# Masks, subtractions and filler products in the first slots of a fused attention and feed-forward kernel

### What does this kernel compute?

```python
x = x + jnp.tanh(g_xattn[0]) * xattn(layernorm(x), ctx_512, ctx_512, q_norm_w, k_norm_w, w_out)
x = x + jnp.tanh(g_ffn[0]) * ffn(layernorm(x), W0, bias0, W1, bias1)
...
def xattn(q, k, v, q_norm_w, k_norm_w, w_out):   # 16 sequences of 128 tokens, 16 heads of 32, 4 groups of keys
    q, k = rope(rms_norm(q, q_norm_w)), rope(rms_norm(k, k_norm_w))
    scores = jnp.where(causal, einsum(q, k) * scale, -1e+30)
    return (softmax(scores) @ v) @ w_out.T
...
def ffn(x, W0, bias0, W1, bias1):                # 512 -> 2048 -> 512
    D = gelu(x.astype(float16) @ W0.T + bias0).astype(float16)
    return (D @ W1.T + bias1).astype(float16)
```

### Which lines change?

In slots 0 to 4 `copy_mixed(s - 1)` moves behind the third group of masks. Of the first five subtractions of W0, which all stood at the end of slot 0, one stays there, three go to the ends of slots 1 to 3, and the fifth joins three others in slot 5. In the SyncE queue the loads of sequences 6 to 9 come ahead of all stores of W0. The filler product ahead of the transposes of groups 2 and 3 is gone, and ten filler products stand between `scores(0)` and slot 0's loop body.

```diff
-W0_SUBS = {0: range(0, 5), 5: range(5, 8)}
+W0_SUBS = {0: (0,), 1: (1,), 2: (2,), 3: (3,), 5: range(4, 8)}
...
             load(5)
-            for f in range(5):
-                store_w0(f)
             for f in range(12, FC):
                 load_w0(f)
-            for f in range(5, SPLIT_EARLY):
-                load(f + 1)
+            for s in range(6, X_RING):
+                load(s)
+            for f in range(SPLIT_EARLY):
                 store_w0(f)
-            load(9)
...
-                mask_and_max(s, (0, 1))
+                mask_and_max(s, (0, 1, 2))
                 if s:
                     copy_mixed(s - 1)
-                mask_and_max(s, (2, 3))
+                mask_and_max(s, (3,))
                 invert(s, 0)
...
                         else:
                             pe.wait_ge(probs_copied[g - 2], s + 1)
-                            keep_busy(bank, 1)
...
             scores(0)
             pe.wait_ge(rope_made, 1)
+            keep_busy(ps_ffn[0], 10)
             for s in range(EARLY):
```

### What does the profiler show before the change?

The page is one execution under the profiler, slowest core; times in us unless marked ns, Lnnn a source line. Parts: engine busy times, 40 slices in busy tenths (PEclk is TensorE's granted clock), DMA queues, the critical chain, the costliest instruction groups (busy, mean ns, idle before and its releaser), DMA issues.

```text
span 414.2 us, 7026 instructions
## 1 busy us (share of the span) xinstructions
PE 394.9 (95%) x2244; PEld 283.1 (68%) x2244; DVE 252.7 (61%) x953; ACT 221.7 (54%) x677; POOL 167.7 (40%) x172
## 2 busy tenths in 40 slices
PE   8489998999999999999999999999999999999995
PEld 3355555576766868677676867677686867888884
DVE  5898889998799673765837373775726323222121
ACT  2788888959677260957746260956756201333000
POOL 4668984744955272452727072451704000000000
PEclk9889999999999999999999999999999999999999
DMA  6995000389570211446460210356460000782001
GB/s 178 338 366 163 2 3 0 104 305 408 171 278 2 71 45 59 159 157 200 151 206 2 68 48 25 107 169 208 130 228 0 25 27 25 248 298 89 27 25 51
DMA packets 28211, 53.50 MB, mean 129 GB/s; under 512 B 3088, under 2 KB 13456, under 8 KB 28048
## 3 DMA queue, kind: packets, MB, share of 16 engines
q1 hardware_dynamic: 27456, 52.97, 38.2%
q10 hardware_dynamic: 720, 0.10, 0.1%
HBM read 40.48 MB, written 12.58 MB: 128 GB/s over the span
## 4 chain that ended last, share of the span: by engine, by line
PE 61%; ACT 11%; POOL 11%; DVE 8%; issue 5%; DMA 3%; SPq 0%; POOLq 0%; ACTq 0%; DVEq 0%
PE bank L947 29%; PE bank L927 18%; PE bank L890 5%; ACT probs L451 4%; PE bank L844 4%; POOL probs L373 3%; ACT L485 2%; POOL probs_odd L373 2%; DVE w_split L662 2%; ACT probs L448 2%; PE bank L878 2%; DMA ctx_ring<-in_ctx 2%; POOL qk_sin L364 2%; POOL qk_cos L361 1%; PE bank L862 1%
## 5 line engine op out<-in xcount | busy, mean ns | idle before, releaser
L947 PE MATMUL bank<-w_split,hidden 128*128 128x512 f32 x512 | 129.3, 405 | 0.0
L947 PEld LDWEIGHTS bank<-w_split,hidden 128*128 128x128 f32 x512 | 94.5, 188 | 28.7 <-issue 8.1
L927 PE MATMUL bank<-x_t,w_ring 128*128 128x512 f32 x384 | 93.1, 397 | 0.4
L927 PEld LDWEIGHTS bank<-x_t,w_ring 128*128 128x128 f32 x384 | 71.2, 188 | 21.5 <-issue 5.3
L481 ACT ACTIVATE hidden<-bank,bias 128x512 f16<-128x512 f32 x64 | 43.9, 686 | 60.9 <-PE bank L927 55.5
L451 ACT ACTIVATE probs<-probs,minus_max 128x128 f32<-128x128 f32 x176 | 67.9, 388 | 13.7 <-DVE minus_max L590 13.7
L373 POOL TENSOR_TENSOR probs<-probs,inv_sum 128x512 f32<-128x512 f32 x54 | 61.3, 1156 | 30.1 <-DVE inv_sum L613 30.1
L685 DVE CAST hidden<-hidden 128x512 fp32r<-128x512 f16 x64 | 33.9, 536 | 49.5 <-ACT hidden L481 49.5
L890 PE MATMUL bank<-w_out,mixed_t 128*128 128x512 f32 x128 | 58.5, 599 | 4.3 <-DVE mixed_t L636 4.1
L361 POOL TENSOR_TENSOR qk_cos<-qk_normed,rope_cos 128x640 f32<-128x640 f32 x15 | 23.3, 1553 | 89.2 <-DVE qk_normed L579 89.2
L590 DVE CUSTOM_DVE_ANT_0 probs<-bank,causal 128x128 f32<-128x128 f32 x224 | 49.1, 284 | 8.5 <-PE bank L862 8.5
(11 more groups left out here) (76 smaller groups left out, 455.5 us busy)
## 6 DMA issues: line engine op xcount, KB each, us to landing
w_ring<-w_split_out SPq DMA_DIRECT2D x48, 512.0 KB, 4.2
w_raw<-in_w_t SPq DMA_DIRECT2D x32, 256.0 KB, 5.1
w_split_out<-w_split SPq DMA_DIRECT2D x16, 512.0 KB, 5.4
x_ring<-in_x SPq DMA_DIRECT2D x16, 256.0 KB, 3.3
out<-x_ring SPq DMA_DIRECT2D x16, 256.0 KB, 2.0
ctx_ring<-in_ctx SPq DMA_DIRECT2D x16, 64.0 KB, 3.4
w_out<-in_w_out_t SPq DMA_DIRECT2D x1, 1024.0 KB, 7.9
norm_w<-in_q_norm_w SPq DMA_DIRECT2D x1, 256.0 KB, 3.5
```

Source lines behind the costliest of these rows:

```text
L927: last = nc.tensor.matmul(ps_ffn[f % 2][:, :], halves[:, cols], x_t[:, k, :], start=(k == 0 and half == 0), stop=(k == KC - 1 and half == 1))
L947: last = nc.tensor.matmul(ps_ffn[t % 2][:, :], hidden[:, f, t * P:(t + 1) * P], w_split[:, f, half * D:(half + 1) * D], start=(f == 0 and ...
```

### How fast was the old version?

| what | value |
|---|---|
| time, median of 3 (lowest to highest) | 416.44 us (415.73 to 416.47) |
| profiled execution: time, span | 416.25 us, 414.2 us |
| busy: PE, DVE, ACT, POOL | 394.9, 252.7, 221.7, 167.7 us |
| 0 to 12 us: PE busy, granted clock, DMA share | 10.09 us, 1.00, 0.69 |
| 12 to 24 us | 6.30 us, 0.72, 1.09 |
| 24 to 36 us | 10.74 us, 1.00, 1.05 |
| 36 to 48 us | 11.08 us, 1.00, 0.03 |
| 48 to 60 us | 11.08 us, 1.00, 0.01 |
| 60 to 72 us | 10.63 us, 1.00, 0.00 |
| 72 to 84 us | 11.33 us, 1.00, 0.36 |
| filler products of `keep_busy` (L825) | 36 instructions, 23.8 to 70.2 us |

### Did it help?

About level: a run takes 0.38% less time than it did.

The changed kernel took 414.69 us (median; 414.06 to 415.28) against 416.44 us, a ratio of 0.9962 with a 95% interval of 0.9948 to 0.9976. Measured again in a later series it took 414.83 us, ratio 0.9958 (0.9943 to 0.9972). So it is faster by 1.7 us; the forecast of 414.1 us was 0.6 us too low, and its range holds the time. The profiled execution took 415.08 us with a span of 413.0 us.

What follows compares the result with a forecast made beforehand. Until about 73 us a ring through GpSimd, TensorE, ScalarE and VectorE sets the slots; then TensorE is nearly always busy, so an earlier feed-forward start reaches the end. 416.4 - 1.8 - 0.7 + 0.2 = 414.1 us, range 412.6 to 415.9.

Steps and rivals of the forecast that it cites:

- Slot 0 to 1: With one subtraction left in slot 0, VectorE is free at about 22.5 us; GpSimd's slot 1 scaling starts 1.8 us earlier.
- Slots 2 to 4: Third mask group fills VectorE's wait for TensorE, reciprocal about 0.4 us earlier, moved subtractions mostly in slack: 0.7 us won.
- The ten fillers: In slot 0's pause of 4.86 us they take 4.35 us; clock stays up, slot 1's scores take 1.17, not 1.94 us.
- The fillers dropped from the slots: In slots 1 to 4, they ended just before their transposes could start, so dropping them gives nothing.
- Slot 5: A fourth subtraction costs 0.65 us or more, against a load wait of 0.40 us that goes: 0.2 us lost.
- The rival: Without fillers in slots 1 to 4 TensorE's clock halves, some 1.5 us a slot, about 419 us; chance of slower 0.07.

### Why was the prediction right, and where it was not?

**The main cause.** Slot 1 starts 1.8 us earlier. VectorE's masks of slot 1 begin at 23.96 instead of 26.53 us, GpSimd's first scaling at 28.97 instead of 30.77 us, and the first feed-forward product at 70.36 instead of 72.66 us. The spread subtractions are needed for it and are not enough. Spread subtractions and earlier loads without the rest took 416.91 us, as long as the kernel before (ratio 1.0001). With the five subtractions put back into slot 0, all else as changed, it was 417.24 us, with the ten fillers taken out 416.83 us in the series in which the changed kernel took 414.83, and with the mask order undone 415.64 us, which is still faster than before. VectorE has to be free early, and TensorE must be at its full clock to deliver; the third mask group ahead of a copy that waits for TensorE is worth another 0.8 us at the first feed-forward product. The fillers and the mask order were not tried alone, nor was the order of the loads.

**Slot 0 to 1, forecast 1.8 us: measured 1.80 us.** The time was right by a route that was partly wrong. The forecast had VectorE ready at about 22.5 us; it was ready at 23.96, since normalising slot 2's input took 1.26 and 1.06 us beside GpSimd's scaling instead of 0.53 and 0.27. It cost nothing, because the exponentials began only at 25.48 us, behind the copies of the transposed probabilities. Putting a second subtraction into slot 0 moved the first feed-forward product by 0.2 us only, which shows that slack.

**Slots 2 to 4, forecast 0.7 us: almost nothing reached slot 5.** The mechanism, reciprocals held by the exponentials and no longer by the masks, is there: in slot 3 the reciprocal waits 0.48 us for the exponentials, and with the old order the first feed-forward product came 0.8 us later, at 71.18 us. GpSimd's first scalings did come earlier, by 1.80, 2.02, 2.06 and 2.11 us in slots 1 to 4. But this is the term that was sized worst. The subtraction put into the slot lengthens the later pair of scalings from 2.32 to 2.48 us, and TensorE, which transposes behind that pair, did not follow: it starts its projection in slot 4 only 1.83 us earlier (60.84 against 62.67), VectorE waits 0.40 us for that projection, and scales that slot's last probabilities 1.84 us earlier (66.62 against 68.46). So 0.04 us came on top of the 1.80. With the old order the lead shrinks over these slots, from 1.52 us at slot 1's scaling (29.25 us) to 1.01 us at VectorE's scaling in slot 4 (67.45 us): the new order keeps the lead and adds nothing. The forecast had the moved subtractions mostly in slack; the longer scalings show that they are not, though how much of the shrinking is theirs was not measured by itself.

**The ten fillers.** "Fit in the pause, so that the clock should not fall" held: 4.58 us in a pause of 4.86, granted clock 1.00. The forecast priced them at the 0.8 us of the scores alone. Without them the slots were 0.05 to 0.5 us later, but 2.0 us were missing in the time. The rest goes from slot 7 on, which the forecast did not look at: in the two profiled executions without them GpSimd's sixth cast of W1 came 1.0 and 1.6 us later, TensorE paused 2.60 and 2.38 us ahead of slot 7's scores, and behind the first of these pauses the clock fell to half. With that cast moved to slot 6, taking the fillers out changed 413.50 to 414.06 us only.

**The fillers dropped from the slots, forecast to give nothing.** The reason given, that each ended just before its transposes could start, holds in slots 2 and 3, where in the kernel before the last transposes follow GpSimd's scaling by 0.06 and 0.05 us. It fails in slot 4. There the scaling is VectorE's, from 68.46 to 69.75 us, and TensorE works off fillers (L825) between the transposes. The timeline of TensorE before, and after:

```profile
68.99 0.70 PE L825 MATMUL bank<-rope_cos,ident 128*128 128x256 f32 x2
69.53 0.60 PE L844 MATMUL bank<-ident,probs 128*128 128x128 f32 x4
69.96 0.60 PE L825 MATMUL bank<-rope_cos,ident 128*128 128x256 f32 x2
70.40 0.60 PE L844 MATMUL bank<-ident,probs 128*128 128x128 f32 x4
70.83 0.61 PE L902 MATMUL bank<-ident,x_normed 128*128 128x128 f16 x8
```

```profile
67.46 1.23 PE L841 MATMUL bank<-ident,probs 128*128 128x128 f32 x8 [0.40 <-DVE probs L627]
68.53 0.61 PE L899 MATMUL bank<-ident,x_normed 128*128 128x128 f16 x8
```

From the start of VectorE's scaling to the first feed-forward product it is 4.20 and 4.21 us in the two profiled kernels with these fillers, and 3.73 or 3.74 us in the nine without. So dropping them gave TensorE 0.46 us, which is how 1.84 became 2.30. It was no gain in the end: from the first feed-forward product to the third it is 8.59 and 8.60 us with the fillers and 9.06 or 9.07 us without, since VectorE's copy and ScalarE's first gelu come no earlier for it. "Nothing" was the right size by luck.

**Slot 5, forecast 0.2 us lost: measured 0.1 us.** The subtractions grew from 4.39 to 4.98 us, and the load wait of 0.40 us behind them went, as forecast; VectorE's next work began 1.73 us earlier (81.34 against 83.07) where the subtractions had begun 1.84 us earlier, and slot 6's transposes began 1.75 us earlier. The rest of what TensorE loses between 2.30 and 1.75 us is the 0.46 us above. The subtraction is not cheap for that: with it moved to slot 0, the load wait gone all the same, the stretch from the third product to slot 6 took 11.06 instead of 11.70 us.

**Slot 7, a term that was missing.** Of 1.8 us won at 116 us, 1.2 were left at slot 7's scores: TensorE's pause there grew from 1.03 to 1.66 us in the profiled execution, and was 1.21 us in a second one. GpSimd's sixth cast of W1 had kept only those 1.2 us too (100.44 against 101.62). The forecast took TensorE from 73 us on as always busy and shifted it as a whole. It is not: GpSimd casts six chunks of W1 in slot 5, in the order in which they land, and slot 7's rotary products stand behind the sixth. With that one cast moved to slot 6 the pause was gone and the kernel took 413.50 us. The sum of what was measured is 1.80 + 0.04 - 0.09, or 1.75 us at slot 6, and slot 7 takes 0.2 to 0.6 us more in the two profiled executions; the medians differ by 1.7 us, and single runs of the changed kernel lie up to 1.6 us apart. The forecast of 2.3 us came within 0.6 us because its largest term, slot 0 to 1, was right. The 0.7 us for slots 2 to 4 was not, slot 7 was not in it, and its range of 3.3 us is wide enough for both.

**The rival.** It was that without fillers in the slots the clock falls in the pauses. It did not: the clock was 1.00 from 24 to 60 us, with pauses of at most 1.03 us. In the profiled executions, up to slot 7, it fell only behind longer ones, the 4.86 us of slot 0, 2.96 us at the copy of mixed values when the subtractions were put back, and 2.60 us ahead of slot 7's scores. Pauses of 1.66 and 2.38 us ahead of those scores, in two other profiles, were not followed by a fall. The Trainium skill, "TensorE: Matmul & The Clock Gate", Part 1, says that the monitor of activity runs freely and doesn't start anew with a kernel, so that the turn comes at another point from run to run; by that rule the same kernel can fall in one run and not in the next. These runs agree: with the subtractions put back, eleven runs showed a mean clock of 0.992 to 0.996 and one showed 1.000, and that one took 415.77 us, 1.5 less than the median.

### What carries over to other kernels?

Moving work off a busy engine pays only as far as the next thing that its instructions wait for in order, so a spread can be worthless alone, and a new order harmful without it, where the whole is worth 1.7 us: test the parts by taking one out of the whole, and not only by adding one. A gain on one engine is a gain only if the engines it meets next come earlier too: compare the same event on each of them before counting it. A stretch in which the limiting engine seems always busy still has waits that are paced by something else, here by transfers that another engine takes in order, and a gain won ahead of it has to be followed past each of them. A filler belongs where a pause is both long and on the way to work that is on the path, and its worth includes what a lower clock does much later.

### What did the runs show of the hardware?

- Two VectorE instructions stretch beside GpSimd: normalising 128x512 and 128x128 fp32 values from 0.53 and 0.27 us to 1.26 and 1.06 us, four subtractions of W0 to 4.98 us where one in slot 0 took 0.64. The Trainium skill, "SBUF — State Buffer", section "Who interferes with whom", calls the pair of ports that the two engines share an exclusive lock. The subtractions read two tensors in SBUF and agree; the normalising instructions read one tensor, so by these rows one tensor input was enough.
- Without the ten fillers at 14 us the third chunk of W1 landed 6.9, 7.0 and 7.3 us after GpSimd's first cast in three profiled kernels, at 95 us; in the eight other profiles it was 5.6 to 6.5 us. Two of those eight, the kernel before and the one with only the subtractions and loads changed, lack the ten fillers as well (5.9 us in both), so their absence alone does not bring the late landing. Its load is issued at the same distance from that cast, 1.4 us behind it (89.74 - 88.35 without the fillers, 89.63 - 88.23 with them). What links a transfer to TensorE's fillers 70 us earlier, if anything does, is not shown and stays open.
